# The skip term D times xs moves from a TensorE product to a ScalarE copy and a GpSimd add, with new places for the steps

## The diff under test

The product with w_skip and the matrix itself go. ScalarE writes xs_d = D * xs ahead of the decays of each sequence, and GpSimd adds it to the first half of y_pair after the third pair. The lead of the search, the orders of the stages on three engines and nearly all places are other numbers.

```diff
-LEAD = dict(picks=0, search=52, middle=108, mixer=176)
+LEAD = dict(picks=0, search=53, middle=108, mixer=176)
-PE_ORDER = ("middle", "search", "picks", "mixer")
-ACT_ORDER = ("middle", "mixer", "search", "picks")
-DVE_ORDER = ("middle", "mixer", "search", "picks")
+PE_ORDER = ("search", "mixer", "middle", "picks")
+ACT_ORDER = ("mixer", "search", "middle", "picks")
+DVE_ORDER = ("mixer", "search", "picks", "middle")
-CONV = 2
-PROJ = 5
-DT = 6
-DELTA = 10
-DECAYS = 11
-SCAN = (19, 20, 22, 27, 28, 34, 35, 38)
-STATE_C = (22, 22, 28, 28, 32, 34, 45, 45)
+CONV = 4
+PROJ = 10
+DT = 11
+DELTA = 15
+DECAYS = 16
+SCAN = (21, 23, 25, 29, 32, 33, 36, 39)
+STATE_C = (22, 25, 30, 33, 33, 38, 39, 42)
...
-X2_TURN = 34
-QKV = 35
-SCORES = 45
-PROBS = 42
-ATTEND = 47
-ATTN_VAR = 45
+X2_TURN = 38
+QKV = 41
+SCORES = 42
+PROBS = 45
+ATTEND = 44
+ATTN_VAR = 47
...
-HOT = (3, 22)
-PICKED = (9, 25)
-SPREAD = (16, 16, 20, 20, 30, 31, 35, 35)
-COEF = (22, 22, 22, 25, 30, 32, 33, 37)
+HOT = (3, 30)
+PICKED = (12, 30)
+SPREAD = (14, 14, 20, 25, 34, 34, 35, 37)
+COEF = (19, 24, 24, 27, 36, 38, 39, 39)
...
@@ GpSimd, mixer
+                        if c == 3:
+                            pool.wait_ge(skip_added.sem, skip_added.at(b))
                         pool.tensor_tensor(y_pair[:], y_pair[:], product, ALU.add).then_inc(pair_added.sem, 1)
+                    if c == 2:
+                        pool.wait_ge(pair_added.sem, pair_added.at(b, c))
+                        pool.wait_ge(xs_d_ready.sem, xs_d_ready.at(b))
+                        pool.tensor_tensor(y_pair[:, 0:T], y_pair[:, 0:T], xs_d[:], ALU.add).then_inc(skip_added.sem, 1)
@@ ScalarE, mixer
                 if slot == DECAYS:
+                    act.wait_ge(skip_added.sem, skip_added.at(b, 0))
+                    act.activation(xs_d[:], xs[:], ACT.Copy, scale=skip_d[:]).then_inc(xs_d_ready.sem, 1)
                     act.wait_ge(delta_ready.sem, delta_ready.at(b))
@@ TensorE, mixer
                         mm(at, y_sum[:, h * P:(h + 1) * P], w_out[:, 0], stop=False)
-                        mm(at, xs[:, h * P:(h + 1) * P], w_skip[:], start=False, stop=False)
                         mm(at, x_t[:, h * P + 1:(h + 1) * P + 1], ident[:], start=False, stop=False)
@@ VectorE, constants
-            vec.tensor_scalar(w_skip[:], w_out[:, 0], skip_d[:], None, ALU.mult).then_inc(consts_vec.sem, 1)
```

More of the change, by code:

```diff
@@ L42 @@
 ROUND = 48
-LEAD = dict(picks=0, search=52, middle=108, mixer=176)
+LEAD = dict(picks=0, search=53, middle=108, mixer=176)
 FIRST_ROUND = (LEAD["mixer"] + ROUND - 1) // ROUND
-PE_ORDER = ("middle", "search", "picks", "mixer")
-ACT_ORDER = ("middle", "mixer", "search", "picks")
-DVE_ORDER = ("middle", "mixer", "search", "picks")
-CONV = 2
-PROJ = 5
-DT = 6
-DELTA = 10
-DECAYS = 11
-SCAN = (19, 20, 22, 27, 28, 34, 35, 38)
-TURN = (19, 19, 21, 21, 28, 30, 34, 37)
-STATE_C = (22, 22, 28, 28, 32, 34, 45, 45)
@@ L57 @@
-FEED = (11, 17, 18, 18, 22, 27, 32, 35)
+PE_ORDER = ("search", "mixer", "middle", "picks")
[7 more added lines that the diff above has]
+SCAN = (21, 23, 25, 29, 32, 33, 36, 39)
+TURN = (19, 19, 22, 26, 29, 31, 35, 38)
+STATE_C = (22, 25, 30, 33, 33, 38, 39, 42)
+FEED = (16, 18, 19, 22, 23, 29, 29, 35)
 MIX_OUT = 45
-MIX_VAR = 46
-MIX_NORM = 47
+MIX_VAR = 45
+MIX_NORM = 46
 LOGITS = 2
@@ L63 @@
 DISTANCES = 5
-FALLOFF = 6
+FALLOFF = 4
 WEIGHTS = 5
[L66 to L70, removed]
-MOE_VAR = 34
-MOE_NORM = 33
-X2_TURN = 34
-QKV = 35
-SCORES = 45
-PROBS = 42
-ATTEND = 47
-ATTN_VAR = 45
-ATTN_NORM = 47
[L81 to L86, removed]
@@ L87 @@
-DOTS = (1, 1, 2, 3, 3, 4, 4, 4)
-MLP_IN = (6, 9, 9, 14)
-MLP_MUL = (7, 12, 14, 19)
-HOT = (3, 22)
-PICKED = (9, 25)
-SPREAD = (16, 16, 20, 20, 30, 31, 35, 35)
-COEF = (22, 22, 22, 25, 30, 32, 33, 37)
-SUM_START = (25, 37)
-SUM_EXPERTS = (25, 25, 30, 31, 39, 42, 43, 44)
-PICKS_VAR = 42
+EXPERT_IN = (6, 7, 17, 17, 19, 19, 22, 25)
+EXPERT_ACT = (5, 11, 17, 17, 19, 22, 22, 24)
+EXPERT_MUL = (10, 13, 17, 17, 20, 22, 24, 27)
+EXPERT_TURN = (11, 15, 18, 18, 20, 23, 26, 27)
+EXPERT_OUT = (13, 17, 25, 25, 26, 27, 29, 29)
@@ new lines @@
+MOE_VAR = 34
+MOE_NORM = 37
+X2_TURN = 38
[4 more added lines that the diff above has]
+ATTN_VAR = 47
+ATTN_NORM = 47
+SIM = (3, 4, 6, 6)
+KEYS_TOP = (7, 12)
+KEYS_NAME = (11, 13)
+PAIRS = 26
+NAME_EXPERTS = 39
+TO_SLOTS = 46
+DOTS = (2, 3, 3, 5, 5, 6, 6, 7)
+MLP_IN = (7, 8, 10, 11)
+MLP_MUL = (9, 9, 13, 17)
+HOT = (3, 30)
+PICKED = (12, 30)
+SPREAD = (14, 14, 20, 25, 34, 34, 35, 37)
+COEF = (19, 24, 24, 27, 36, 38, 39, 39)
+SUM_START = (28, 37)
+SUM_EXPERTS = (32, 32, 34, 34, 39, 40, 42, 42)
@@ L97 @@
+PICKS_VAR = 44
 PICKS_NORM = 47
@@ L212, in build @@
         w_out = sb("w_out", [2, P])
-        w_skip = sb("w_skip", [P])
         moe_gu = sb("moe_gu", [EXPERTS, 2, P])
@@ L262, in build @@
         y_sum = sb("y_sum", [T])
+        xs_d = sb("xs_d", [T])
         def norm_buffers(stage):
@@ L370, in build @@
         consts_pool = signal("consts_pool", 8)
-        consts_vec = signal("consts_vec", 16)
+        consts_vec = signal("consts_vec", 15)
         made = signal("made", 7)
@@ L396, in build @@
         du_ready = signal("du_ready")
+        xs_d_ready = signal("xs_d_ready")
+        skip_added = signal("skip_added")
         scanned = signal("scanned", STATES // 2)
@@ L1396, in _ @@
             vec.tensor_copy(bias_hi[0:96], bias_f[0:96]).then_inc(consts_vec.sem, 1)
+            vec.wait_ge(consts_vec.sem, consts_vec.at(0, 9))
+            vec.tensor_tensor(bias_rest[0:96], bias_f[0:96], bias_hi[0:96], ALU.subtract).then_inc(consts_vec.sem, 1)
             vec.wait_ge(consts_vec.sem, consts_vec.at(0, 10))
-            vec.tensor_tensor(bias_rest[0:96], bias_f[0:96], bias_hi[0:96], ALU.subtract).then_inc(consts_vec.sem, 1)
-            vec.wait_ge(consts_vec.sem, consts_vec.at(0, 11))
             vec.tensor_copy(bias_mid[0:96], bias_rest[0:96]).then_inc(consts_vec.sem, 1)
             vec.tensor_copy(bias_3[0:1], bias_hi[0:1]).then_inc(consts_vec.sem, 1)
-            vec.wait_ge(consts_vec.sem, consts_vec.at(0, 13))
+            vec.wait_ge(consts_vec.sem, consts_vec.at(0, 12))
             vec.tensor_tensor(bias_rest[0:96], bias_rest[0:96], bias_mid[0:96], ALU.subtract).then_inc(consts_vec.sem, 1)
             vec.tensor_copy(bias_3[32:33], bias_mid[32:33]).then_inc(consts_vec.sem, 1)
-            vec.wait_ge(consts_vec.sem, consts_vec.at(0, 15))
+            vec.wait_ge(consts_vec.sem, consts_vec.at(0, 14))
             vec.tensor_copy(bias_3[64:65], bias_rest[64:65]).then_inc(consts_vec.sem, 1)
```

## What the kernel has to compute

```python
def _selective_scan(u, delta, A, Bc, Cc, D):
    def step(h, inp):
        d_t, u_t, B_t, C_t = inp
        dA = jnp.exp(d_t[..., None] * A)
        h = dA * h + (d_t * u_t)[..., None] * B_t[:, None, :]
        y = jnp.einsum('bdn,bn->bd', h, C_t)
        return (h, y)
    ...
    return jnp.moveaxis(ys, 0, 1) + u * D
...
    y = _selective_scan(xs, delta, A, Bc, Cc, D)
    y = jnp.concatenate([y, z], axis=-1)
    return y @ W_out + b_out
```

## Where the time went without the edit

| what | value |
|---|---|
| time, median of 3 runs (lowest to highest) | 2081.64 us (2081.26 to 2082.69) |
| time of the profiled execution | 2082.86 us |
| its span | 2081.0 us |
| TensorE busy (PE) | 1881.7 us, 90% |
| VectorE busy (DVE) | 1773.2 us, 85% |
| ScalarE busy (ACT) | 1298.3 us, 62% |
| GpSimd busy (POOL) | 876.7 us, 42% |
| chain that ended last, by engine | PE 70%; DVE 21%; ACT 3%; issue 2%; POOL 1% |

### Its profile

One profiled execution on the slowest core, in us unless ns is written; L12 is line 12 of the kernel. 1 busy time (PEld: TensorE's weight loads), 2 busy tenths in 40 slices (PEclk: granted clock), 3 DMA queues, 4 the chain that ended last, 5 costly groups with the idle time before them and its releaser, 6 DMA issues.

```text
span 2081.0 us, 43192 instructions
## 1 busy us (share of the span) xinstructions
PE 1881.7 (90%) x14768; PEld 1611.5 (77%) x14768; DVE 1773.2 (85%) x5975; ACT 1298.3 (62%) x3562; POOL 876.7 (42%) x1036
## 2 busy tenths in 40 slices
PE   4477999999999999999999999999999999998876
PEld 2356788888888888888888888888888888887765
DVE  4246999999999999999999999999999999998774
ACT  4465666776666667766666677666666776663421
POOL 2344355543344555533445555434445554334001
PEclk7687999999999999999999999999999999999898
DMA  6111100111111101111111011111110111110000
GB/s 201 44 44 44 44 32 22 44 47 47 45 47 47 45 8 45 47 47 47 45 47 46 8 44 47 47 47 44 47 47 7 45 46 47 47 42 4 3 4 6
DMA packets 33366, 86.87 MB, mean 42 GB/s; under 512 B 4150, under 2 KB 27772, under 8 KB 28796
## 3 DMA queue, kind: packets, MB, share of 16 engines
q1 hardware_dynamic: 32352, 83.91, 11.0%
q10 hardware_dynamic: 796, 0.22, 0.0%
HBM read 79.40 MB, written 4.72 MB: 40 GB/s over the span
## 4 chain that ended last, share of the span: by engine, by line
PE 70%; DVE 21%; ACT 3%; issue 2%; POOL 1%; DVEq 0%; ACTq 0%; POOLq 0%
PE pick L797 24%; PE mid L797 12%; PE pick_sum L797 9%; PE mid_acc L797 8%; PE c_ps L797 5%; DVE hot_lo L1315 3%; PE b_ps L802 3%; PE b_ps L797 3%; DVE state L1065 3%; PE mid L802 3%; PE c_ps L802 2%; DVE dots L1345 2%; DVE hot_hi L1315 2%; DVE pick L1333 2%; DVE pick L1330 2%
## 5 line engine op out<-in xcount | busy, mean ns | idle before, releaser
L564 POOL TENSOR_TENSOR state_c<-state,c_all 128x512 f32<-128x512 f32 x224 | 371.0, 1656 | 24.8 <-DVE state L1065 24.7
L640 ACT ACTIVATE dBu_t<-du_t,b_tok 128x128 f32<-128x128 f32 x1024 | 315.3, 394 | 1.9 <-DVE hi_names L1423 1.4
L592 POOL TENSOR_TENSOR minus_mean_middle<-zero,mean_var_middle 128x2 f32<-128x2 f32 x64 | 12.5, 195 | 707.0 <-DVE mean_var_middle L1047 707.0
L570 POOL TENSOR_TENSOR y_pair<-y_pair,state_c 128x512 f32<-128x512 f32 x224 | 288.6, 1288 | 17.6
L797 PE MATMUL pick_sum<-w_up,dots 128*128 128x128 f32 x2048 | 271.2, 282 | 6.5 <-DVE dots L1345 6.5
L797 PE MATMUL mid<-moe_gu,x_t 128*128 128x256 f32 x1024 | 264.6, 387 | 0.7 <-ACT e_h L622 0.6
L797 PEld LDWEIGHTS pick_sum<-w_up,dots 128*128 128x128 f32 x2048 | 250.1, 195 | 8.7 <-DVE dots L1345 7.1
L797 PE MATMUL pick<-x_t,w_down 128*128 128x256 f32 x1024 | 246.6, 385 | 7.7 <-ACT dots L759 7.0
L759 ACT ACTIVATE dots<-pick 128x512 f32<-128x512 f32 x256 | 149.7, 599 | 111.8 <-PE pick L797 111.6
L797 PEld LDWEIGHTS pick<-x_t,w_down 128*128 128x128 f32 x1024 | 187.7, 191 | 39.3 <-ACT dots L759 15.5
L1145 DVE SCALAR_TENSOR_TENSOR e_w<-e_silu,w_tok,mid 128x128 f32<-128x128 f32 x512 | 153.7, 342 | 60.7 <-ACT e_silu L711 59.6
(11 more groups left out here) (213 smaller groups left out, 4121.6 us busy)
## 6 DMA issues: line engine op xcount, KB each, us to landing
c_all<-c_dram SPq DMA_DIRECT2D x32, 2048.0 KB, 7.2
x_in<-in_x SPq DMA_DIRECT2D x32, 128.0 KB, 2.2
out<-x SPq DMA_DIRECT2D x32, 128.0 KB, 1.8
w_down<-in_down_t SPq DMA_DIRECT2D x1, 1024.0 KB, 7.9
hot_lo<-in_expert_lo SPq DMA_DIRECT2D x1, 1024.0 KB, 7.2
moe_gu<-in_moe_Wg SPq DMA_DIRECT2D x1, 512.0 KB, 4.7
moe_gu<-in_moe_Wu SPq DMA_DIRECT2D x1, 512.0 KB, 6.0
moe_d<-in_moe_Wd SPq DMA_DIRECT2D x1, 512.0 KB, 6.9
```

Source lines behind the costliest of these rows:

```text
L564: pool.tensor_tensor(product, state[:, c % RING], c_all[:, 2 * c:2 * c + 2].rearrange("p n t -> p (n t)"), ALU.mult)\
L570: pool.tensor_tensor(y_pair[:], y_pair[:], product, ALU.add).then_inc(pair_added.sem, 1)
L640: last = act.activation(dBu_t[:, c % 2, n, h], du_t[:, h], ACT.Copy, scale=b_tok[:, h, 2 * c + n:2 * c + n + 1])
```

## On the chip

The edit cost 0.74% of the run time.

The changed kernel takes 2097.54 us (2096.82 to 2099.0), against 2082.0 us for the kernel before on the same chips: a ratio of 1.0074, 95% interval 1.0058 to 1.009, 15.5 us slower. The forecast was 2066 us, and its range ended at 2092 us.

What follows compares the result with a forecast made beforehand. The prediction took TensorE to set the pace, with VectorE close behind. From 2081.6 us it took 14.4 for the removed product and 1 for the new places, giving 2066 us, range 2040 to 2092 us.

Steps and rivals of the forecast that it cites:

- The new places are neutral, 1 us off: New orders and places on the engines: could win or add TensorE idle time, not summable, taken as 1 us off.
- The product comes off TensorE for 0.45 us per sequence, 14.4 us in all: Removed w_skip product on TensorE: 0.23 and 0.22 us per sequence in the two token halves, 14.4 us over 32 sequences.
- The add is 22 us on an engine with 162 us free of each 300: New GpSimd add of 128 x 256: about 0.7 us each, 22 us over 32 sequences, expected to cost little.
- TensorE sets the pace, so what leaves it comes off the round: Full pipeline: TensorE busy 287.81 of 300 us, VectorE 276.49, so work removed from TensorE shortens the round nearly whole.
- The way to a slower kernel: VectorE result just behind a TensorE step needing it: 1 us more waiting in some 36 rounds, 2103 us; slower chance 0.20.

## Afterwards

### Why the prediction was wrong

**The main cause is TensorE's clock, for which the sum had no term.** The new places put the attention scores right behind the q, k and v products. TensorE waits 1.85 us in each round of the pipeline while ScalarE finishes its softplus chain and copies v. Behind that gap, in two rounds of three, the granted clock falls from 1.00 (2.4 GHz) to the half (1.2 GHz) for about 3.4 us, and those rounds are 1.4 to 1.65 us longer than the 59.3 us of the others. Before the change there is no such fall between 300 and 1800 us. With four products that nobody reads run in the gap, and nothing else moved, the clock stayed at 1.00 and the kernel took 2070.1 us in place of 2097.5: the falls cost 27.4 us. The Trainium skill says on the page TensorE: Matmul & The Clock Gate, in the part on the HAM clock gate, that the gate's default is the throttled state and that activity releases it. The run with the filler agrees.

**"The new places are neutral, 1 us off": this step failed.** The prediction put the places at next to nothing because it could not sum them, but their new numbers showed the scores (SCORES = 42) one slot behind their own inputs (QKV = 41), where there had been ten. With the new places alone and the product kept, the kernel took 2129.3 us, and 2097.3 us with the gap filled. So of a loss of 47 us for the places, 32 us were the clock and 15 us were not. In the filled kernel a round is still 0.9 us longer than before (60.2 to 59.3 us), 25 us up to the last sum of y_pair, and the end of the run behind that sum is 9 us shorter. Both float16 compares of VectorE that build the one-hot rows queue behind GpSimd there, 1.73 us per round. That this makes the rounds longer was read from the traces, not isolated.

**"The product comes off TensorE for 0.45 us per sequence, 14.4 us in all": the passes went, but the time did not follow them.** The product is gone from the timeline as said, and no run takes it away by itself. Moving the skip term alone, with every place as before, made the kernel 22.8 us slower (2104.6 us), and in the new places with the gap filled it made it 27.1 us faster (2097.3 to 2070.1). So the sign depends on the places around it. In the traces the first of VectorE's two compares makes the difference: the move lengthened it from 1.20 to 1.77 us in the old places and shortened it from 1.87 to 1.21 us in the new ones.

**"The add is 22 us on an engine with 162 us free of each 300": this step failed.** The duration was right (0.73 us), the price was not. GpSimd's free time is not spread evenly, and in its burst at the end of the scans it takes turns with VectorE. With the skip term moved and all places as before, VectorE's two compares took 1.77 and 3.36 us where they had taken 1.20 and 2.29. Cutting the add to 2 of its 256 columns gave back 17 us. The copy on ScalarE took 0.51 us against an estimate of 0.42; its own share was not measured.

**"TensorE sets the pace, so what leaves it comes off the round": only in part.** In one stretch of the round TensorE waits for a chain through ScalarE, from the projection over the softplus and the decays to the first input of the scan. With two groups of useful sums moved into the gap of the changed kernel, the wait for v went, one of 1.53 us for the scan's input came, the clock still fell, and the kernel took 2092.7 us.

**The way to a slower kernel was named with nearly the right time and another mechanism.** It gave 2103 us for 1 us more waiting per round on a VectorE result. The new wait is longer, 1.85 us, it is on ScalarE, and it does not itself lengthen the round against before: the rounds without a fall are 59.3 us in both kernels. So that its time is near the measured one is luck. The range stopped 5.5 us short.

**The sum as measured.** From 2082, the new places without falls of the clock add 15, the moved skip term takes 27, and the falls add 27: 2097 us. That the kernel with the gap filled, at 2070 us, comes near the forecast of 2066 us is luck too, since it is reached by +15 and -27 and not by -1 and -14.4. Its gain of 12 us lies at the end of the run and not in the rounds: from the last sum of y_pair to the end of the span there are 188.7 us before (2081.0 - 1892.3) and 176.6 with the gap filled (2067.5 - 1890.9). The shorter end goes with the new places: it takes 176.6 to 181.0 us in all five kernels that have them and 186.4 to 188.7 us in the three that have the old ones. Which of the places does it was not tried.

### What to carry to other kernels

Before moving steps in an interleaved schedule, look for a consumer that now stands right behind its producer on the engine that sets the pace. Even a wait that leaves the rest of the round as it was can halve TensorE's clock behind it; read the granted clock of a few microseconds behind each gap, and fill the gap with any product into a free bank if no useful one is there.

Work given to an engine with much free time is priced by what it overlaps. For GpSimd, look at which VectorE operations its next operations will meet (here the two compares of the one-hot rows), and who will be first: 0.73 us of GpSimd work made those compares 1.64 us longer.

### What the runs showed that was not expected

A gap of 1.85 us followed by one of 0.43 us, with TensorE busy around them, was enough for the clock to fall in two rounds of three; in the kernel with the product kept, with a gap of 1.85 us again, the second one 0.3 us at most and rounds of 61.4 us, it fell in every one. Which of the gaps counts, and why one round in three is spared, was not tried.

Products whose results are thrown away made a kernel 1.3% faster (2097.5 to 2070.1 us), and 1.5% in the kernel with the product kept (2129.3 to 2097.3 us).

Being 0.73 us later on GpSimd cost VectorE 1.64 us per round and spared GpSimd next to nothing (3.10 us lost before, 2.92 after), since the two take whole turns: a multiply of 1.27 us lasts 4.37 us when two compares are ahead of it, and a compare of 2.29 us lasts 3.36 us when a multiply is.
